# A hybrid two-layer kernel on eight cores: GpSimd adds one more pair of state halves, and all stages get another order

### What does this kernel compute?

```python
def reference(x, ...):
    xn = layernorm(x)
    x = x + encoder_block(xn, ...) + cell_of_six_nodes(xn, ...)
    xn = layernorm(x)
    x = x + mamba_and_ffn(xn, ...) + mixture_of_experts(xn, ...)
    return x

def step(h, inp):                       # 256 steps, 256 channels, 16 states
    dt_t, B_t, C_t, x_t = inp
    dA = jnp.exp(dt_t[..., None] * A)
    h = dA * h + dt_t[..., None] * B_t[:, None, :] * x_t[..., None]
    y = jnp.sum(h * C_t[:, None, :], axis=-1)
    return (h, y)
```

### What was edited?

Pair 4 joins the pairs whose halves GpSimd adds (`ADD_PAIRS`), so `sum.4` on TensorE is one product and waits for GpSimd's `add.4` where it waited for VectorE's `mix.4`. The list SCHEDULE is another permutation of the same stages, with the zero matmuls in other places, and the table of PSUM banks (BANKS) follows it. Around the change, the old and the new order are these (lines cut to the part that matters):

```diff
-ADD_PAIRS = (1, 3, 5)
+ADD_PAIRS = (1, 3, 4, 5)
...
-sum.1 scan.3 expert_y.0 mix.3 w_down.4 state.5 add.2 add.3 sum.2 decay.5 expert.11+3 add.4 state.6+1 scan.4 state.7 expert.12 expert.13 decay.6 scan.5
-spread_c.4 sum.3 spread_c.5 add.5 w_down.5 w_down.6 decay.7 mix.4 mix.5 add.6 expert.14 scan.6 mix.6 sum.4 scan.7 mix.7 silu.3 spread_c.6 silu.4
-expert.15+1 spread_c.7 n0_apply sum.5 expert_y.1 sum.6 sum.7 w_down.7 silu.5 store silu.6 y add.7 expert_y.2 x2 n2_stats expert_y.3 n2_root silu.7
-n2_apply expert_y.4 h_t expert_y.5 ffn.0 ffn.1 expert_y.6 expert_y.7 ffn_out total
...
+spread_c.3 decay.5 scan.4 add.2 sum.1 expert.11 sum.2 expert_y.0 scan.5 add.3 state.6 w_down.4 add.4 state.7 decay.6 mix.4 spread_c.4 expert.12
+w_down.5 spread_c.5+4 sum.3 decay.7 expert.13 add.5 w_down.6 mix.5 w_up.7 spread_c.6+1 sum.4 silu.2 scan.6 expert.14+2 mix.6 w_down.7 scan.7 silu.3
+expert.15 silu.4 n0_apply mix.7 silu.5 expert_y.1 add.6 spread_c.7 sum.5 add.7 y silu.6 sum.6 sum.7 expert_y.2 x2 n2_root silu.7 n2_stats n2_apply
+expert_y.3 expert_y.4 h_t expert_y.5 ffn.0 expert_y.6 ffn.1 store expert_y.7 ffn_out total
```

More of the change, by code:

```diff
@@ L83 @@
 SCHEDULE = """
[L84 to L103, removed]
@@ L104 @@
-sum.1 scan.3 expert_y.0 mix.3 w_down.4 state.5 add.2 add.3 sum.2 decay.5 expert.11+3 add.4 state.6+1 scan.4 state.7 expert.12 expert.13 decay.6 scan.5
-spread_c.4 sum.3 spread_c.5 add.5 w_down.5 w_down.6 decay.7 mix.4 mix.5 add.6 expert.14 scan.6 mix.6 sum.4 scan.7 mix.7 silu.3 spread_c.6 silu.4
-expert.15+1 spread_c.7 n0_apply sum.5 expert_y.1 sum.6 sum.7 w_down.7 silu.5 store silu.6 y add.7 expert_y.2 x2 n2_stats expert_y.3 n2_root silu.7
-n2_apply expert_y.4 h_t expert_y.5 ffn.0 ffn.1 expert_y.6 expert_y.7 ffn_out total
+warm prep_stats prep_apply prep_t fold_k.0 a_stack.0 fold_q.0 fold_v.0 k.0 q.0 aproj max.B.0 a_stack.1 max.B.1 top.B.0 top.B.1 v.0 top.B.2 w_down.0
@@ new lines @@
+fold_k.1 top.B.3 max.B.2 rows.B.1 max.B.3 score.B.0 exp.B.0 fold_k.2 fold_q.1 rows.B.3 score.B.1 score.B.2+1 exp.B.1 exp.B.2 score.B.3 values.B.0.0
+values.B.0.1 exp.B.3 out.B.0 table t_rows.0 post_b.0 fold_q.2 fold_q.3 ctx.0 late.0 node.0 top.B.4 k.1 q.1 max.B.4+3 top.B.5 max.B.5 k.2 fold_q.4
+max.B.6+2 prep_root t_rows.1 max.B.7 rows.B.5 top.B.6 top.B.7 fold_k.3 exp.B.4 score.B.4 rows.B.7+1 fold_v.1 exp.B.5 score.B.5 scaled.0 score.B.6
+top.A.0 fold_v.2 pads exp.B.6 fold_k.4 v.1 score.B.7 max.A.0 values.B.1.0 values.B.1.1 fold_k.5 post_b.1 max.A.1 add.0 t_rows.2 top.A.1 max.A.2
@@ new lines @@
+top.A.2 scaled.1 scaled.2 bias_end exp.B.7 a_write out.B.1 ctx.1 top.A.3 top.B.8 node.1 xn_bo max.A.3 top.B.9 q.2 v.2 top.B.10 max.B.8+1 max.B.9
+w_down.1 arrange.0 k.3 fold_v.3 max.B.10 rows.B.9 max.B.11 score.B.8 top.B.11 t_rows.3 exp.B.8 rows.A.0 rows.B.11 score.B.9 score.B.10 fold_q.5
+exp.B.9 fold_v.4 score.B.11 max.A.4 pos.0 exp.B.10 late.1 exp.B.11 values.B.2.0 values.B.2.1 top.A.4 rows.A.1 out.B.2 scaled.3 post_b.2 top.A.5
+exp.A.0 score.A.0 top.B.12 max.A.5 late.2 ctx.2 values_a scaled.4 node.2 score.A.1 exp.A.1 top.B.13 q.3 v_read k.4 max.B.12 max.B.13 values.A.0.0
@@ new lines @@
+top.B.14 max.B.14 v.3 top.B.15 out.A.0 rows.B.13 max.B.15 exp.A.2 score.A.2 post_a.0 max.A.6 exp.A.3 top.A.6 score.A.3 rows.B.15+2 pos.1 exp.B.12
+rows.A.2 fold_v.5 score.B.12 exp.B.13 score.B.13 values.A.1.0 score.B.14 arrange.1 score.B.15 out.A.1 exp.B.14 post_a.1 values.B.3.0 values.B.3.1
+top.A.7 w_down.2 score.A.4 exp.B.15 max.A.7 out.B.3 post_b.3 score.A.5 exp.A.4 ctx.3 rows.A.3 exp.A.5 node.3 exp.A.6 score.A.6 score.A.7 top.B.16 q.4
+exp.A.7 values.A.2.0 max.B.16 out.A.2 max.B.17 top.B.17 out.A.3 values.A.3.0 pos.2 post_a.2 post_a.3 top.B.18 max.B.18 pos.3 max.B.19 rows.B.17
@@ new lines @@
+wo_root gather exp.B.16 v.4 top.B.19 score.B.16 rows.B.19 score.B.17 score.B.18+2 w_up.0 exp.B.17 exp.B.18 score.B.19 scaled.5 exp.B.19 values.B.4.0
+values.B.4.1 post_b.4+1 out.B.4 k.5 ctx.4 wo_y node.4 w12 q.5 bias_ff wo_apply dt_fold.0 w_up.1 max.B.20 top.B.20 max.B.21 top.B.21 ab_t dt_fold.1
+top.B.22 max.B.22 rows.B.21 exp.B.20 max.B.23+1 score.B.20 v.5 rows.B.23 consts exp.B.21 score.B.21 score.B.22 top.B.23 ff_y exp.B.22 ff_root att
+score.B.23 ff_apply w_up.2 values.B.5.0 values.B.5.1 exp.B.23 post_b.5+1 out.B.5 ctx.5 end_y node.5+2 end_apply end_x z_t+27 expert.0+4 o_write
@@ new lines @@
+n0_stats expert.1+3 n1_apply silu.0 end_root conv inproj xc bcdt+2 dtend bc soft expert.2+4 dtx n0_root decay.0 state.0+2 scan.0 expert.3 state.1
+expert.4 o_read state.2 decay.1 state.3 mix.0 decay.2 expert.5+1 scan.1 spread_c.0+2 expert.6 w_up.3 expert.7 expert.8 w_down.3 spread_c.1 mix.1
+decay.3 w_up.4 w_up.5 router expert.9 expert.10+1 scan.2 silu.1 skip sum.0 add.1 rank spread_c.2 mix.2 state.4 scan.3 w_up.6 decay.4 state.5+1 mix.3
+spread_c.3 decay.5 scan.4 add.2 sum.1 expert.11 sum.2 expert_y.0 scan.5 add.3 state.6 w_down.4 add.4 state.7 decay.6 mix.4 spread_c.4 expert.12
@@ L108 @@
+w_down.5 spread_c.5+4 sum.3 decay.7 expert.13 add.5 w_down.6 mix.5 w_up.7 spread_c.6+1 sum.4 silu.2 scan.6 expert.14+2 mix.6 w_down.7 scan.7 silu.3
+expert.15 silu.4 n0_apply mix.7 silu.5 expert_y.1 add.6 spread_c.7 sum.5 add.7 y silu.6 sum.6 sum.7 expert_y.2 x2 n2_root silu.7 n2_stats n2_apply
+expert_y.3 expert_y.4 h_t expert_y.5 ffn.0 expert_y.6 ffn.1 store expert_y.7 ffn_out total
 """.split()
 BANKS = (
-    "0120120101010120120121212120120120202012012012121210210212121021021010101203714560237102710271271027102712172172172172"
@@ L113 @@
-    "71207120712"
+    "0120120101010120120120202102102102020210210210101201201202020120120101010213704562137021702170271027102702702702707270"
+    "20712071207"
 )
```

### What does the profiler show before the change?

The page is one execution under the profiler, slowest core; times in us unless marked ns, Lnnn a source line. Parts: engine busy times, 40 slices in busy tenths (PEclk is TensorE's granted clock), DMA queues, the critical chain, the costliest instruction groups (busy, mean ns, idle before and its releaser), DMA issues.

```text
span 215.1 us, 4021 instructions; the slowest of 8 cores (212.6 to 215.1 us)
## 1 busy us (share of the span) xinstructions
PE 202.6 (94%) x1539; PEld 138.8 (65%) x1539; DVE 114.6 (53%) x212; ACT 112.9 (52%) x201; POOL 50.8 (24%) x62
## 2 busy tenths in 40 slices
PE   8999999999999999999998899798998899999993
PEld 3767477756776667565655668354765556677993
DVE  1455028446917175142802752461399999995622
ACT  2245662633264735656283317303999999993240
POOL 6720492000000000000000500611008737921400
PEclk9999999999999999999999958999999999999999
DMA  5999753257572000000071000290000001001000
GB/s 105 288 317 286 146 52 41 30 134 225 192 216 95 3 0 3 0 0 3 3 144 51 0 3 0 50 320 26 2 0 0 5 0 49 0 0 52 0 3 24
DMA packets 20931, 15.42 MB, mean 72 GB/s; under 512 B 14344, under 2 KB 17288, under 8 KB 20912
## 3 DMA queue, kind: packets, MB, share of 16 engines
q1 hardware_dynamic: 20912, 15.16, 27.2%
HBM read 13.98 MB, written 0.92 MB: 69 GB/s over the span
## 4 chain that ended last, share of the span: by engine, by line
PE 78%; DVE 7%; ACT 5%; issue 3%; POOL 3%; DMA 3%; SPq 1%; DVEq 0%; ACTq 0%; POOLq 0%
PE strips L833 11%; PE strips L799 11%; PE attn_out L847 6%; PE ps L999 5%; PE ps L1055 5%; PE ps L820 5%; ACT probs L1153 3%; PE ps L734 3%; DMA first_pack<-in_b_first 3%; PE ps L1069 3%; PE ps L745 2%; PE ps L637 2%; PE attn_out L1069 2%; DVE row_max_B L1374 2%; PE ps L871 2%
## 5 line engine op out<-in xcount | busy, mean ns | idle before, releaser
L1153 ACT ACTIVATE probs<-strips 128x1024 f32<-128x1024 f32 x32 | 31.9, 1022 | 16.6 <-PE strips L833 16.2
L1374 DVE TENSOR_REDUCE row_max_B<-strips 128x4 f32<-128x1024 f32 x24 | 28.8, 1224 | 21.8 <-PE strips L799 21.6
L833 PE MATMUL strips<-q_heads_b,k_heads_b 32*128 32x256 f32 x192 | 24.4, 410 | 0.1
L799 PE MATMUL strips<-k_heads_b,q_heads_b 32*128 32x256 f32 x192 | 21.6, 417 | 1.0 <-DVE row_max_B L1374 0.7
L1683 POOL TENSOR_TENSOR rstd_wo<-veps_wo,half_neg 128x2 f32<-128x2 f32 x1 | 0.7, 730 | 85.7 <-DVE veps_wo L1344 85.7
L833 PEld LDWEIGHTS strips<-q_heads_b,k_heads_b 32*128 32x128 f32 x192 | 16.1, 189 | 3.8 <-issue 0.6
L799 PEld LDWEIGHTS strips<-k_heads_b,q_heads_b 32*128 32x128 f32 x192 | 13.6, 191 | 5.4 <-issue 2.4
L1725 POOL TENSOR_TENSOR hb<-nt,e_k 128x1024 f32<-128x1024 f32 x5 | 11.8, 2364 | 20.4 <-DVE e_k L1503 15.9
L1374 DVE TENSOR_REDUCE row_max_A<-strips 128x4 f32<-128x1024 f32 x8 | 9.8, 1226 | 9.9 <-PE strips L799 9.5
L1237 ACT ACTIVATE strips<-wmq,side_pack 128x255 f32<-128x255 f32 x32 | 13.2, 474 | 0.0
L847 PE MATMUL attn_out<-probs,vb 128*32 128x256 f32 x192 | 12.6, 385 | 0.6 <-ACT probs L1153 0.4
(11 more groups left out here) (331 smaller groups left out, 410.6 us busy)
## 6 DMA issues: line engine op xcount, KB each, us to landing
pos<-t_scr SPq DMA_DIRECT2D x16, 192.0 KB
w_e<-in_w_e SPq DMA_DIRECT2D x8, 256.0 KB, 7.3
probs<-in_w_e SPq DMA_DIRECT2D x8, 256.0 KB, 5.8
pack_room<-in_b_pack SPq DMA_DIRECT2D x2, 640.0 KB, 10.5
hb<-in_b_pack SPq DMA_DIRECT2D x2, 640.0 KB, 13.3
work<-in_b_pack SPq DMA_DIRECT2D x1, 640.0 KB, 8.4
side_pack<-in_side SPq DMA_DIRECT2D x1, 528.0 KB
t_scr<-table_row SPq DMA_DIRECT2D x16, 32.0 KB, 3.3
```

Of the source, the lines that this page charges most:

```text
L799: mm = pe.matmul(o[:, (2 * h + qc) * L:(2 * h + qc + 1) * L], head_of(q_heads, kind, u, h, qc * P, P), head_of(k_heads, kind, u, h, 0, L), ...
L833: mm = pe.matmul(o[:, (2 * h + kc) * L:(2 * h + kc + 1) * L], head_of(k_heads, kind, u, h, kc * P, P), head_of(q_heads, kind, u, h, 0, L), ...
L1153: act.activation(heads.rearrange("p h a b -> p (h a b)"), strip_half(b, "score", kind, u), ACT.Exp).then_inc(s_exp, 1)
L1374: dve.tensor_reduce(out=top.rearrange("p q h -> p h q"), in_=strip_half(b, "max", kind, u).rearrange("p (h q t) -> p h q t", h=UNIT, q=HAL ...
```

### How fast was the old version?

| what | value |
|---|---|
| time, median of three runs | 222.99 us (215.75 to 223.62) |
| profiled execution, its own time | 217.02 us |
| its span (slowest core, core 0) | 215.1 us |
| spans of the other seven cores | 212.6 to 213.5 us |
| TensorE busy | 202.6 us (94%) |
| VectorE busy | 114.6 us (53%) |
| ScalarE busy | 112.9 us (52%) |
| GpSimd busy | 50.8 us (24%) |
| granted TensorE clock, core 0 / other cores | 0.984 / 0.998 to 1.000 |

### What did the forecast say?

VectorE was taken to set the pace in the changed stage, with TensorE and GpSimd nearly full. That stage's 0 to +0.6 us, zeros up to 1.5 and 1 to 2 back summed to about -0.5: 215.0 us, range 211.5 to 221.5.

### Did it help?

| what | before | after |
|---|---|---|
| time, median of six runs each | 216.39 us (215.16 to 223.62) | 223.18 us (220.32 to 242.23) |
| profiled execution, its own time / span of its slowest core | 217.02 / 215.1 us | 220.32 / 218.5 us |
| spans of the seven other cores | 212.6 to 213.5 us | 216.0 to 216.7 us |
| TensorE busy | 202.6 us (94%) | 204.4 us (94%) |
| matmuls of TensorE | 1539 | 1544 |

The account below looks back on a forecast made before the run.

Parts of the forecast that it names:

- The product saved by the added GpSimd work: At `sum.4` in the Mamba block: one product instead of two saves TensorE 0.86 us, at most 0.4 of it kept.
- The forecast delay by GpSimd: Between `mix.4` and `sum.4`: 1.27 us of added GpSimd work lets `sum.4` start at 187.3 instead of 186.64; `sum.7` ends 0.6 us later.
- VectorE sets the pace there: At the end of the scan: VectorE's last `mix` ends at 194.06 us and TensorE trails it by 0.4 us.
- The stretch that the prediction did work out: From the start of `sum.4` to the end of `sum.7`: 9.5 us of TensorE work, ending at 196.8 against 196.2 us.
- The 1 to 2 us expected back around the store and the load back: Front, 105 to 130 us: TensorE waits for a store and its load back; moving the weights' load out returns 1 to 2 us.
- The zeros: Front half: seven more zero matmuls at 0.22 us cost up to 1.5 us, if none falls into a wait.
- The way to slower that the prediction named: Front attention units: five waits of 1 us for row maxima or exponentials, plus 0.6 us, give 221.5 us; slower by over 2%: 0.10.
- The lower clock: Front, 105 to 130 us, granted clock 0.88: part of the drop that makes one core 2 us slower perhaps goes away.
- a sum of -0.5: Whole kernel: the terms of the changed stage and the front half add up to about -0.5 us, called no change.

### Why the prediction of no change was wrong

The main cause of the measured outcome is the new order of the stages, which makes TensorE's fixed list slower on every core: 3.4 us between the same instructions of the two traces (210.31 to 213.68 us at the last addition), 1.6 to 1.7 of it in the attention stages and 1.7 in the Mamba block. The new attention stages with the old Mamba block lost 1.4 us in front of that block and nothing within it; the old attention stages with the new Mamba block lost 1.7 us within it and nothing in front. Each order came with its own table of PSUM banks, which these runs do not separate from it. What goes with the rest of the measured ratio, from about 1.015 to 1.028, is a lower granted clock of single cores, which also hit the kernel before, but in fewer runs.

- **The product saved by the added GpSimd work was right in kind.** The prediction gave 0.86 us of TensorE, of which at most 0.4 could be kept. In the new order, taking the add out again cost 0.60 us, so more than that was kept. The named part of the change is a gain there.
- **The forecast delay by GpSimd (0.6 us, as the add of pair 4 would hold up its sum) failed as a cause.** In the changed kernel no wait of TensorE is for the adds. The wait exists only where TensorE comes to these sums early: with the add in the old order it waited 1.7 us for GpSimd, and the block took 1.14 us longer.
- **"VectorE sets the pace there" is the step that failed in the Mamba block.** By it the prediction put the rest of TensorE's list at nothing: it reckoned from `mix.4` on, as if all ahead of it came as before. But in the kernel before TensorE already ended the scan: it waited for no `mix`, VectorE was only 0.4 us ahead when the last sum began, and then waited 1.15 us for its end. The new order made TensorE's list slower: it has 3.9 us of waits in the block instead of 1.8 us, among them 0.8 us for a `mix` that now stands behind the ranking of the experts on VectorE. Its last sums end 3 us after VectorE's last `mix`, and VectorE waits 2.46 us for them. The stretch that the prediction did work out was sized well: from the start of `sum.4` to the end of `sum.7` it had 9.5 us, and 9.7 us were measured (189.82 to 199.55). It is the start of `sum.4` that came 3.2 us later than before, where 0.7 was forecast; about half of this came from the attention stages. With the first part of the block in the old order again, 0.93 of the 1.70 us lost in the block came back; the rest is in the later part of the order, whose single causes were not separated.
- **The 1 to 2 us expected back around the store and the load back failed.** TensorE did not wait for the load back: before the change it had landed at about 112.4 us (issued at 109.0, landed 3.4 us later), 4 us before its product began at 116.8. The 1.4 us of gaps from 105 to 130 us were 0.6 on ScalarE, 0.4 on VectorE and 0.4 that the profile puts to no other engine. So the weights' load that moved away gave nothing: the product comes 1.38 us later than before, as the product of node 3 ahead of it already did (1.40 us).
- **The zeros (up to 1.5 us for seven) were mis-sized.** Without them the Mamba block starts 0.59 us earlier, 0.14 of which was there at 9 us, and still 1.08 us later than before the change. Three of them stood in a wait, so leaving them out turned 0.65 us of zeros into 0.66 us of idle time.
- **The way to slower that the prediction named, five waits of 1 us for row maxima or exponentials, is not the one that came.** On core 1 TensorE waited 2.4 us for these in front of the Mamba block instead of 2.0 us (sums of the gaps in the two traces).
- **What did cost in the front was seen only later:** useful work moved out of a wait (the fold of node 3's query weights, now ahead of node 0's product), and ScalarE's exponential moved ahead of a copy that TensorE waits for. The timelines of ScalarE on core 1, first before, then after (start, duration):

```profile
69.66 0.38 ACT L1172 ACTIVATE ctx_bt<-ps 128x256 f32<-128x256 f32 x1 [1.99 <-PE ps L881]
69.94 0.38 ACT L1138 ACTIVATE va<-ps 128x256 f32<-128x256 f32 x1
70.20 1.03 ACT L1153 ACTIVATE probs<-strips 128x1024 f32<-128x1024 f32 x1
```

```profile
69.74 1.03 ACT L1153 ACTIVATE probs<-strips 128x1024 f32<-128x1024 f32 x1 [1.61 <-PE strips L799]
70.66 0.38 ACT L1172 ACTIVATE ctx_bt<-ps 128x256 f32<-128x256 f32 x1
```

  The exponential (1.03 us) runs first, the copy behind it. With both places put back and the three zeros left out, the product of node 0 came 0.40 us and that of node 2 0.99 us earlier, but half of that was lost again by node 3, where the scores then waited for the later exponential; 0.6 us remained at the start of the Mamba block. The rest of the front's loss, about 0.8 to 1 us, was not traced to single stages by a run.
- **The lower clock was expected to go away in part; it came in all four changed runs that were compared,** in the profiled one in the same stretch as before (from 125 us on, from 124 us before the change), and in two of the four it was deeper: with a mean clock of 0.969 a core took 220.9 to 221.3 us instead of about 216. A forecast of 215.0 us with a sum of -0.5 starts from about 215.5 us, a run without such a core; the profiled one, with it, took 217.02. Why the changed kernel meets it more often is open. It is not the seven zeros alone: without them a core at 0.969 took 221.0 us in the profiled execution. Nor does it need the new attention stages ahead of the fall: with the old ones and the new Mamba block all three compared runs had a core at 0.982.

### What carries over to other kernels?

When one fixed list per engine is permuted, the one named edit may be the smallest part of the change: follow the bottleneck engine's list from wait to wait on both orders, and look at each copy or reduction that it waits for and at what now stands ahead of that on its own engine. Filler matmuls count as busy; a wait filled with zeros is still a wait, and useful work that once stood there is now on the path. An add moved to another engine paid here only where the consumer came to it late: it gained 0.6 us in one order and, with the same instruction, cost 1.1 us in the other.

### What did the runs show of the hardware that was not expected?

The granted clock fell on single cores while the others of the chip ran the same instructions at 1.00. In the changed kernel core 2, on which it fell, had TensorE busy for 16.69 us from 105 to 123 us, and core 1, which kept 1.00, for 16.77 us. The steps were few: where a single core fell, its mean was 0.982 to 0.984 (some 2 to 3 us longer) or 0.967 to 0.969 (about 5 us longer); in the traces these are 6.8 and 13.7 us at half clock. In other runs of the kernel before, two neighbouring cores (2 and 3, or 6 and 7) fell together to 0.94 and took 220.5 to 221.8 us. In the kernel without the seven zeros, core 4 kept the half clock from 129 to 138 us while TensorE was busy all the time there:

```profile
126.00:129.00 3.00, 3.00 (x20) 2.13 (x19) 2.00 (x2) 0.47 (x1) 0.00 (x0) 0.65 0.02 5
129.00:138.00 9.00, 9.00 (x50) 6.29 (x52) 2.12 (x9) 4.62 (x6) 0.72 (x1) 0.50 0.00 0
```

As the time is that of the slowest of eight cores, one such core sets it; the cores of one run have to be read side by side before a difference of 2 us is put down to the kernel.
